# Last layer: the left pad of the relative scores is filled by GpSimd in SBUF in three copies, not by ScalarE out of PSUM

### Which function is being tuned?

```python
# 64 batches, 128 positions (the attention runs over axis 1), 12 heads of 16
qkv = _layernorm(h) @ qkv_w.T + qkv_b
attn_scores = jnp.einsum('bhtd,bhsd->bhts', q, k)
rel_pos = jnp.clip(rng[None, :] - rng[:, None], -16, 16) + 16     # 33 values
rel_scores = jnp.einsum('bhtd,tsd->bhts', q, rel_pos_emb[rel_pos])
attn = jax.nn.softmax((attn_scores + rel_scores) * scale, axis=-1)
out = jnp.einsum('bhts,bhsd->bhtd', attn, v)
h = h + out.reshape(Bx, Tx, 192) @ out_w.T + out_b
```

### What was edited?

ScalarE no longer writes the pad. It writes the 33 values alone. GpSimd waits for them, then copies the first value of each head over that head's 111 pad columns in SBUF, four heads per instruction. The store now waits for GpSimd's semaphore `pad_ok`.

```diff
@@ pool_steps, body: after the rsqrt of "z" and "ln", before the rsqrt of "emb"
+                if l == 1 and st.has("r"):
+                    b = st.two("r")
+                    pool.wait_ge(S["r_sb"], upto(st.tile("r")))
+                    settle(pool, spare)
+                    for g in range(0, H, 4):
+                        edge = rpad[b][:, g:g + 4, LPAD:LPAD + 1].to_broadcast([128, 4, LPAD])
+                        ins = pool.tensor_copy(rpad[b][:, g:g + 4, 0:LPAD], edge)
+                    ins.then_inc(S["pad_ok"], 1)
@@ act_steps, relative_out
                         dst = rpad[b][:].rearrange("p (g a) j -> p a g j", g=G)
-                        act.activation(dst[:, :, :, 0:LPAD], src[:, :, :, 0:1].to_broadcast([128, A, G, LPAD]),
-                                       ACT.Copy)
                         act.activation(dst[:, :, :, LPAD:LPAD + REL], src, ACT.Copy).then_inc(S["r_sb"], 1)
@@ last layer, block.sync: before the store of rpad
-                        sp.wait_ge(S["r_sb"], upto(t))
+                        sp.wait_ge(S["pad_ok"], upto(t))
```

More of the change, by code:

```diff
@@ L290, in tower @@
         NAMES = ("idx_ok", "emb_rd", "mv_ok", "rs_ok", "mvb_ok", "rsb_ok", "pool", "dve", "xn_ok", "xT_ps",
-                 "xT_sb", "qk_ps", "q_sb", "k_sb", "r_ps", "r_sb", "v_ps", "v_sb", "s_ps",
+                 "xT_sb", "qk_ps", "q_sb", "k_sb", "r_ps", "r_sb", "pad_ok", "v_ps", "v_sb", "s_ps",
                  "s_rd", "s_sub", "p_sb", "pt_ps", "pt_sb", "o_ps", "o_sb", "oT_ps", "oT_sb", "y_ps", "y_ok",
                  "mvz_ok", "rsz_ok", "zn_ok", "zT_ps", "zT_sb", "lg_ps", "lg_sb")
-        ONLY = [("mvb_ok", "rsb_ok", "h1"), ("r_ps", "r_sb", "s_rd", "rst", "rld")]
+        ONLY = [("mvb_ok", "rsb_ok", "h1"), ("r_ps", "r_sb", "pad_ok", "s_rd", "rst", "rld")]
         L = [{n: sem(f"L{l}_{n}") for n in NAMES if n not in ONLY[1 - l]} for l in range(2)]
```

### Where does the old version spend its time?

How to read it: one execution, slowest core, us unless ns; L and a number is a source line. 1 busy time by engine, 2 the same in 40 slices (tenths; PEclk the granted TensorE clock), 3 DMA queues, 4 the chain that set the end, 5 groups by cost and what they waited for, 6 DMA issues and landing times. The chain is left out here.

```text
span 1992.4 us, 59631 instructions
## 1 busy us (share of the span) xinstructions
PE 1617.7 (81%) x19240; PEld 1477.4 (74%) x19240; DVE 1328.9 (67%) x3156; ACT 1136.9 (57%) x3215; POOL 596.2 (30%) x1168
## 2 busy tenths in 40 slices
PE   3999999995000068999999999976999999999975
PEld 3888888884000068999999999966888888888862
DVE  5888888885322134555555555537899999999955
ACT  2888888883000022333333333327999999999950
POOL 4554555541466600000000000023444444444310
PEclk9999999997555588999999999988999999999988
DMA  5222222210122289888888888837777777777723
GB/s 146 70 79 74 75 79 75 75 57 15 51 69 69 69 228 266 231 234 236 238 235 233 240 229 235 235 107 210 220 210 209 213 212 212 210 213 209 201 71 126
DMA packets 377518, 322.01 MB, mean 162 GB/s; under 512 B 55451, under 2 KB 338543, under 8 KB 377455
## 3 DMA queue, kind: packets, MB, share of 16 engines
q1 hardware_dynamic: 357790, 287.49, 50.0%
q0 software_dynamic: 15360, 31.48, 5.6%
q10 hardware_dynamic: 4304, 2.23, 0.4%
HBM read 209.51 MB, written 111.60 MB: 161 GB/s over the span
## 5 line engine op out<-in xcount | busy, mean ns | idle before, releaser
L1289 ACT ACTIVATE prob<-ps_s,b1s 128x256 f32<-128x256 f32 x432 | 181.7, 472 | 368.7 <-PE ps_s L1273 368.7
L1273 PE MATMUL ps_s<-xhi,w1hi_c 128*128 128x256 f32 x864 | 239.3, 295 | 2.6 <-DVE xhi L1311 2.6
L1273 PE MATMUL ps_s<-xhi,w1lo_c 128*128 128x256 f32 x864 | 229.5, 283 | 0.0
L1303 DVE CAST w1hi_c<-score 128x768 fp32r<-128x768 f32 x144 | 74.1, 557 | 228.7 <-DMA score<-w1h 228.7
L1236 PE MATMUL ps_t<-ident,xs 128*128 128x128 f32 x144 | 38.4, 293 | 221.5 <-DMA score<-w1h 220.9
L1248 PE MATMUL ps_v<-probT,prob 128*128 128x192 f32 x864 | 213.4, 329 | 0.0
L1248 PE MATMUL ps_k<-probT,prob 128*128 128x192 f32 x864 | 212.9, 328 | 0.0
L327 POOL COPY idx<-posi 128x1 uint32 (+1 forms) x64 | 11.7, 182 | 633.5 <-DVE posi L1379 632.5
L392 PE MATMUL ps_q<-xT,wqk_c 128*128 128x128 f32 x1536 | 196.0, 278 | 0.6 <-ACT xT L660 0.5
L1236 PEld LDWEIGHTS ps_t<-ident,xs 128*128 128x128 f32 x144 | 20.5, 143 | 229.8 <-DMA score<-w1h 220.2
L392 PEld LDWEIGHTS ps_q<-xT,wqk_c 128*128 128x128 f32 x1536 | 189.0, 195 | 1.3 <-ACT xT L660 1.0
(11 more groups left out here) (207 smaller groups left out, 4527.8 us busy)
## 6 DMA issues: line engine op xcount, KB each, us to landing
rel_d<-rpad SPq DMA_DIRECT2D x64, 864.0 KB
relb<-rel_d SPq DMA_DIRECT2D x64, 768.0 KB, 4.7
probT<-w2h SPq DMA_DIRECT2D x72, 576.0 KB, 4.2
score<-w1h SPq DMA_DIRECT2D x72, 384.0 KB, 3.2
score<-w1h SPq DMA_DIRECT2D x144, 192.0 KB, 3.9
xs_d<-zrow SPq DMA_DIRECT2D x64, 216.0 KB
xs<-xs_d SPq DMA_DIRECT2D x72, 192.0 KB, 2.5
ys_d<-ys SPq DMA_DIRECT2D x72, 192.0 KB, 5.1
```

The costliest lines, as they stand in the source:

```text
L1273: last = pe.matmul(dst, w, x, start=(k == 0), stop=(k == len(terms) - 1))
L1289: last = act.activation(hT[b][:, c, :], ps_s[:, j, (c % 2) * BLK:(c % 2) * BLK + BLK], ACT.Gelu, bias=b1s[b][:, c:c + 1])
L1303: ch.step(dve.tensor_copy(w1hi[b][c][:], w1[b][c]))
```

### How fast was the old version?

| | before |
|---|---|
| time, median of three runs | 2006.72 us |
| time of the profiled execution | 1994.19 us, span 1992.4 us |
| last layer, first to last score add (line 731, x63 of 64 in the trace) | starts at 1362.3 us and 1912.2 us |
| busy in 1600 to 1700 us: PE, PEld, DVE, ACT, POOL | 99.67, 89.79, 93.36, 93.94, 43.17 us |
| ScalarE pad (line 651) and values (line 653), median of one | 1273 and 508 ns |
| load of `relb`, 768 KB, median from issue to landing | 4.7 us |

### What happened to the run time?

The edit cost 0.67% of the run time.

The changed kernel takes 2019.58 us, the median of 11 runs (2010.25 to 2037.71), against 2006.61 us before, also of 11 (2002.76 to 2013.17). The ratio is 1.0067, 95% interval 1.004 to 1.0094: 13 us more. The profiled execution took 2014.12 us (1994.19 before), its span is 2012.4 us.

What follows compares the result with a forecast made beforehand. It took TensorE as nearly full, but the store, load and add path as tighter: about 8 us of lateness over 64 tiles, less 3 for the filling, makes 5 us more, 2011.5 us, range 2001 to 2028.

Steps and rivals of the forecast that it cites:

- the side: Whole kernel: slower by over 0.2%, chance 0.48; within 0.2%, 0.30; faster by over 0.2%, 0.22.
- ScalarE's 1.27 us per tile are hidden behind TensorE: Last layer's steady part: the 1.27 us per tile taken off ScalarE gain nothing, as TensorE is busy 99.62 of 100.
- The filling of the pipeline: While the pipeline fills, ScalarE's relief is not hidden behind TensorE and gains 2 to 4 us in all.
- The copies take 1.5 to 2.1 us: GpSimd's three pad copies take 1.5 to 2.1 us per tile; the store leaves 0.5 to 1.0 us later.
- The path has no slack: ScalarE's values, store, load, VectorE's add: the add already waits for the load in 27 of 63 tiles, 19.7 us.
- 0.48 us are absorbed: Between normalised rows and TensorE's transpose 0.48 us absorb lateness; the remaining 0 to 0.5 us spreads over two tiles.
- The way to the other side: GpSimd copies at memset rate, store as early as before, earlier exponentials shorten the first tiles' waits: 2001 us.

Runs made afterwards that it cites:

- the copies aside: Kernel before, ScalarE still writing the pad and the store as early, plus GpSimd's three copies into a dead tile: 2020.74 us, ratio 1.0082.

### Why the prediction had the side right and the size too small

**The main cause.** The pad now ends later, because GpSimd's three copies take 1.72 us in the mean and begin only after ScalarE's values; the store, the load and VectorE's add follow it. With the rsqrt of the outputs' norm moved ahead of GpSimd's gathers (the second cause, below) but the store still waiting for the copies the kernel was at 1.0106 of before (1.0074 to 1.0138); with the same copies and the same order, but the store waiting for ScalarE's pad, it was at 1.0015 (0.9991 to 1.0039). So, with the copies being made in both, letting the store wait for them costs about 0.9%, even with ScalarE relieved of its pad. In the changed kernel the store leaves 0.74 us later in the mean (2.63 us after ScalarE begins on `rpad`, 1.89 before), the add waits for its load 37.6 us in place of 19.7, and a tile takes 9.08 us in place of 8.85, the mean of 63. These last figures are of one profiled execution each, which took 2014.12 and 1994.19 us: 20 us apart, where the medians are 13 apart.

**A second cause is as large by itself.** The three copies end after the statistics that GpSimd's next work needs, and push the norm's rsqrt, both gathers and the rsqrt of the outputs' norm back. With the store not late at all, copies into a dead tile made the kernel as slow (1.0082); with ScalarE relieved and the store earlier too (1.008). VectorE's outputs instruction (the add of the attention's outputs to `hres`) then sat idle 30.7 and 32.5 us in 500, against 8.6 before. Moving the rsqrt of the outputs' norm ahead of the gathers took that away (1.0015), although the norm's rsqrt still started 0.59 us after its statistics (0.08 before). The move also brought VectorE's add of `hres` and `emb` from 476 ns back to 352, but that add was not the cost: memsets in place of the copies left it at 345 ns and the kernel at 1.008, with the outputs instruction idle 30.4 us. So the place of the outputs' rsqrt is what cost, and the lateness of the norm's rsqrt cost nothing that could be measured.

**The two do not add up, and mending one alone gives nothing back.** With the store early and the order as it is the kernel stayed at 1.008, with the order mended and the store late at 1.0106, and with both mended it came to 1.0015. That in the changed kernel the late store is the one that binds is read from its trace: the add waits 28.4 us in 500 for its load (12.8 before) and the outputs instruction only 5.8 us (8.6 before). The store made late with nothing else changed paces the tiles nearly the same, 8.99 us from the 10th to the 61st add against 9.01 in the changed kernel and 8.84 before. By its time that run lost 6 us, with an interval from 1 to 14, so it neither reaches the 13 us with certainty nor falls short of them, and no run shows by its time which of the two it is.

Step by step:

- **ScalarE's 1.27 us per tile are hidden behind TensorE.** Right, as far as the noise lets one see. With no pad written at all the kernel was at 0.9985 (0.9956 to 1.0013), and with one copy of the three on GpSimd at 1.0002 (0.9978 to 1.0026).
- **The filling of the pipeline gives 2 to 4 us.** Not seen: the first add of the layer came at 1353.3 us in place of 1354.4, 1.1 us earlier, but the nine tiles behind it took 82.7 us in place of 79.0. In the profiled execution the time from the last add to the first instruction of the closing stage even grew, from 27.6 to 34.5 us, with a granted clock of 0.60 there in place of 0.87.
- **The copies take 1.5 to 2.1 us and the store leaves 0.5 to 1.0 us later.** Right: 1.54 to 2.01 us from 1400 to 1900 us, 1.72 in the mean, and 0.74 us.
- **The path has no slack, because the add already waits 19.7 us for the load.** The conclusion held, the reading did not carry it. With the rsqrt of the outputs' norm moved ahead of the gathers in the kernel before, the add waited 43.0 us over the layer (28.2 before, all 64 counted in both) and the tiles still came at 8.83 us. An engine that arrives earlier waits longer at the same place. What did show the missing slack was the store made 0.93 us later with nothing else changed: 2012.05 us, ratio 1.0038 (1.0006 to 1.0069).
- **0.48 us are absorbed and the rest is spread over two tiles, 0.125 us per tile in the middle.** This is the term that was mis-sized: it measured 0.22 us per tile, 14 us over the layer in place of 8. Clear of the filling, from the 10th to the 61st add, it was 0.17 (9.01 against 8.84). With the gain of the filling taken off, 5 us were forecast and 13 came. The sum counted what the store loses and not that VectorE's own instructions become longer beside the copies. From 1400 to 1900 us its add of `hres` and `emb` takes 0.40 us in the mean and up to 0.71, against 0.35 before, and `zn` 0.40 against 0.38, 0.07 us per tile together. What these cost the tile is not shown: the late store alone had neither (0.35 and 0.37 us) and came to 8.99 us. Nor did the sum look at what stands behind the copies in GpSimd's order, which by itself cost as much, so that the kernel would have been slower, as forecast, even if the store's path had had slack.
- **The way to the other side was copies as fast as a memset.** It did not come. The run nearest to it, the one with one copy of three and the store 0.4 us earlier than before, took 2003.47 us, ratio 1.0002, so that even then nothing is gained.
- **The range, 2001 to 2028 us.** The measured 2019.58 lies in it, but its upper end, 21 us above before, is more than the terms of the sum give (at most 16 us, less 2 of the filling).

The Trainium skill, *SBUF — State Buffer*, section "Who interferes with whom", says that a VectorE instruction with two SBUF inputs contends with a GpSimd instruction that reads SBUF and not with one that only writes, and that `tensor_scalar` may take the shared pair in a 2-port mode. The runs agree: beside copies the add of two SBUF tiles took 476 ns (353 before); beside memsets it took 345, but the `tensor_scalar` took 536 (375 before).

What stays open: how much of the changed kernel's loss is the store's lateness alone and how much those holds. With its order mended the changed kernel had the add of `hres` and `emb` at 0.42 us and `zn` at 0.43, against 0.36 and 0.38 with the store early, so the 0.9% above hold both. The late store by itself gave 1.0038 (1.0006 to 1.0069), the changed kernel 1.0067 (1.004 to 1.0094), and with its order mended 1.0106 (1.0074 to 1.0138); the first and the last of these differ by more than their intervals. A changed kernel with faster copies at the same place was not tried.

### What carries over to other kernels?

Before work goes to an engine that looks idle, mark the moment at which that engine's next input arrives, and ask whether the new work ends before it; here 0.6 us of copies fitted and 1.7 us did not, though GpSimd was busy only 42% of the time. Where it does not fit, look at each thing behind it: the norm's rsqrt half a microsecond late cost nothing that could be measured, and the rsqrt of the outputs' norm did. Time that is off the bounding engine is not worth a later producer on a chain of store, load and add that runs through DRAM. Idle time in front of an instruction tells where an engine waits, and not that an earlier arrival would be worth anything: move it and measure.

### What did the runs show that was not expected?

- VectorE's outputs instruction reads one tile from PSUM and one from SBUF, and starts late when GpSimd's small rsqrt (128 x 1) falls on it: 30.7 us of idle time in 500 with the copies aside, 2.8 with the rsqrt moved. By the same section of the Trainium skill, *SBUF — State Buffer*, "Who interferes with whom", an instruction with at most one SBUF input, outside the 2-port modes, does not contend with GpSimd. The runs show that the rsqrt's place decides, and not by what mechanism. The gather issued just ahead of the rsqrt does not hold the instruction by itself: with the rsqrt moved and the copies aside it starts while that issue still runs, 0.66 us before its end in the median.
- The granted clock of TensorE in the 27 us behind the last add of the layer was 0.81 to 0.88 in eight of the eleven profiles (0.88 in those of before, with the late store, with no pad and with one copy), but 0.63 in the changed kernel, 0.60 with the memsets and 0.59 with the rsqrt moved in the kernel before. In the changed kernel the stretch from 1915 to 1920 us, in which TensorE was busy only 1.97 of 5 us, had 0.75, and 1920 to 1925, with TensorE busy throughout, had 0.50, which is 1.2 of 2.4 GHz. From the last add to the closing stage this execution took 6.9 us more than that of before (34.5 against 27.6). One profile each does not tell whether the change brings that. The clock of whole executions speaks for neither: its median is 0.917 in 13 of the changed kernel (0.908 to 0.923) and 0.917 in 29 of the kernel before, taken beside the late store (0.911 to 0.924).

```profile
1910.00:1915.00 5.00, 5.00 (x76) 4.24 (x74) 1.97 (x7) 3.83 (x9) 2.25 (x5) 1.00 0.90 264
1915.00:1920.00 5.00, 1.97 (x28) 1.67 (x28) 4.96 (x5) 0.92 (x3) 0.00 (x0) 0.75 0.50 131
1920.00:1925.00 5.00, 5.00 (x58) 4.08 (x58) 1.24 (x5) 2.11 (x3) 0.74 (x2) 0.50 0.32 97
```

These three rows are the changed kernel's busy times by stretch (PE, PEld, DVE, ACT, POOL, then clock, DMA share, GB/s): the clock is full while TensorE is busy, and falls after the gap, while it is busy again.
